# Unit 1's rotation on ScalarE and GpSimd, the feed-forward part in units 6 and 7, and the output projection over two units in one PSUM bank

### What is the reference?

```python
# per batch element: x (1024, 256); H = 16 heads, KD = VD = 64
xn = layernorm(x)
q, k, v = split(xn @ W_in.T + b_in)            # three times (16 heads, 1024, 64)
q, k = rope(q), rope(k)                        # y_lo = lo*cos + hi*sin; y_hi = hi*cos - lo*sin
att = softmax(causal(q @ k.T / 8))
a = (att @ v) @ W_out.T + b_out
xr = mu_r * xn + (1 - mu_r) * shifted(xn)      # shifted by one row
xk = mu_k * xn + (1 - mu_k) * shifted(xn)
f = sigmoid(xr @ W_r) * (relu(xk @ W_k) ** 2 @ W_v)
out = x + a + f
```

### Which lines change?

Unit 1's projections leave PSUM through ScalarE, which adds the bias (`lift`); Pool makes the four products with sine and cosine and both sums. In `beginning()` the second half of unit 1's projection stands among the maxima of unit 0 instead of behind them, and `bo` (the bias of the output projection) and `xb` stand behind the transposition of the maxima (`mt`) instead of ahead of it. In unit 0 the steps of the projections, of `hi` and `whi` and of `vproj` are those of every other unit. No part of the feed-forward quarters but the scaling and the mixing of quarter 0 is done ahead of unit 6: quarters 0 and 1 and the first product of 2 are in unit 6, the rest in unit 7, with the mixing cut in four events. The output projection adds the products of units u-1 and u in one bank, and VectorE adds the bank to the output once; y is kept in two buffers. The third run of warm-up products is 6 long instead of 10. `relu` and `gate` share the space of the weight buffers.

```diff
 FFN_IN_UNIT = {
-    0: ((2, "ffk", 0), (3, "ffr", 0), (7, "ffv", 0)),
-    NP - 3: ((0, "ffs", 1), (2, "ffx", 1)),
-    NP - 2: ((1, "ffk", 1), (3, "ffr", 1), (5, "ffv", 1), (7, "ffs", 2), (8, "ffx", 2)),
-    NP - 1: ((0, "ffk", 2), (3, "ffr", 2), (4, "ffv", 2), (5, "ffs", 3), (6, "ffx", 3), (8, "ffk", 3), (10, "ffr", 3), (11, "ffv", 3)),
+    NP - 2: ((0, "ffk", 0, 0), (1, "ffr", 0, 0), (2, "ffv", 0, 0), (3, "ffs", 1, 0)) + mixes(1, (4, 4, 5, 5)) +
+            ((6, "ffk", 1, 0), (7, "ffr", 1, 0), (8, "ffv", 1, 0), (8, "ffs", 2, 0)) + mixes(2, (9, 9, 10, 10)) + ((11, "ffk", 2, 0),),
+    NP - 1: ((0, "ffr", 2, 0), (2, "ffv", 2, 0), (3, "ffs", 3, 0)) + mixes(3, (4, 4, 5, 5)) + ((7, "ffk", 3, 0), (8, "ffr", 3, 0), (11, "ffv", 3, 0)),
 }
+MAX_COUNTS = {NP - 2: (0, 0, 0, 0, 4, 4, 4, 2, 2, 4, 4, 0)}
 MAX_COUNT = (0, 0, 0, 4, 2, 3, 4, 2, 2, 4, 3, 0)
...
# slot(u)
-        first_half, second_half = ((0, 1), (7, 8)) if u else ((4, 5), (8, 9))
+        for half, (first, second) in enumerate(((0, 1), (7, 8))):
...
-    work[2 if u else 0] += v_jobs[:1]
+    work[2] += v_jobs[:1]
-    work[11 if u else 1] += v_jobs[1:]
+    work[11] += v_jobs[1:] + [(kind, dict(f=f)) for s, kind, f, part in FFN_IN_UNIT.get(u, ()) if (s, kind) == (11, "ffk")]
+    if has_prev and (pu % 2 or not has_next):
+        for s, k in ((5, 2), (6, 3)):
+            work[s].append(("oproj", dict(k=k, u=pu, both=pu % 2 == 1)))
     if has_prev:
-        for s, k in ((5, 2), (6, 3)):
-            work[s].append(("oproj", dict(k=k, u=pu)))
         late[3] += [("sum", dict(half=1, u=pu)), ("norm", dict(half=1, u=pu))]
-    for s, k in ((9, 0), (10, 1)):
-        work[s].append(("oproj", dict(k=k, u=u)))
+    if u % 2:
+        for s, k in ((9, 0), (10, 1)):
+            work[s].append(("oproj", dict(k=k, u=u, both=True)))
...
# beginning()
-    ev += proj(0, 1)[1:] + [half_("radd", 0, 1), v(1), ("spread", {})] + mx(0, 8) + [v(2), ("bo", {})] + mx(8, 12) + [("ffs", dict(f=0))]
-    ev += mx(12, 16) + [v(3), half_("hi", 0, 1)] + mx(16, len(CHUNKS)) + [("mt", dict(u=0)), ("xb", {}), half_("lo", 0, 1)]
-    ev += proj(1, 1) + [half_("radd", 1, 1), ("wv", dict(u=2))] + weights_of(2)[1:2] + [half_("hi", 1, 1), half_("lo", 1, 1), ("ffx", dict(f=0))] + weights_of(2)[2:]
+    ev += [v(1)] + mx(0, 4) + [("spread", {})] + mx(4, 8) + lifted(1) + [half_("radd", 1, 1)] + mx(8, 12) + [v(2), ("ffs", dict(f=0))]
+    ev += mx(12, 16) + [v(3), half_("hi", 0, 1)] + mx(16, 20) + [("wv", dict(u=2)), half_("hi", 1, 1)] + weights_of(2)[1:2] + mx(20, len(CHUNKS))
+    ev += [("mt", dict(u=0)), ("bo", {}), ("xb", {}), half_("lo", 0, 1), half_("lo", 1, 1)] + [("ffx", dict(f=0, part=part)) for part in range(4)] + weights_of(2)[2:]
...
# TensorE
-                    ins = mm(g[:, D * k:D * k + D], y_sb[:, P * t:P * t + P], wo_sb[:, e.u, :], start=True, stop=True)
+                    for u in range(e.u - 1 if e.both else e.u, e.u + 1):
+                        ins = mm(g[:, D * k:D * k + D], y_sb[u % 2][:, P * t:P * t + P], wo_sb[:, u, :], start=u < e.u or not e.both, stop=u == e.u)
...
# ScalarE
+            def do_lift(e):
+                act.wait_ge(g_ready, e.job.after("g_ready"))
+                act.wait_ge(turns_in_0, 16 * N_PROJECTIONS[0])
+                A(lifted_of(e), g_ps[e.job.bank][:, :], ACT.Identity, bias=bqk_sb[:, e.u, e.part:e.part + 1]).then_inc(lifted, 1)
...
# GpSimd
+            def do_turn(e):
+                if e.u == 1:
+                    pool.wait_ge(lifted, e.before("lifted"))
+                    pool.wait_ge((turns_in_0, turns_in_1)[e.half], 16 * N_PROJECTIONS[e.half])
+                    pool.wait_ge(lo_ready, e.before("lo_ready"))
+                    turned = rope_of(e)
+                    cos, sin = (t[:, HALF * e.half:HALF * e.half + HALF] for t in (cos_sb, sin_sb))
+                    for into, turn in ((1, sin), (2, cos)) if e.part == 0 else ((0, cos), (3, sin)):
+                        tt(turned[:, into, :], lifted_of(e), turn, ALU.mult).then_inc(spun, 1)
...
```

More of the change, by code:

```diff
@@ L68, with __init__ @@
 FIRST_MAXIMA = [i for first, last in ((4, 8), (16, 20), (0, 4), (8, 16), (20, 24)) for i in range(first, last)]
-WARM_FIRST, WARM_NEXT = 14, 10
+WARM_FIRST, WARM_NEXT, WARM_LAST = 14, 10, 6
 class Event:
-    def __init__(self, kind, counted, counted_with, half=0, c=0, part=0, k=0, n=0, u=0, idx=0, f=0, cols=(0, HALF)):
+    def __init__(self, kind, counted, counted_with, half=0, c=0, part=0, k=0, n=0, u=0, idx=0, f=0, cols=(0, HALF), both=False):
         self.kind, self.counted, self.counted_with = kind, counted, counted_with
         self.cols = slice(*cols)
+        self.both = both
         self.half, self.c, self.part, self.k, self.n, self.u, self.idx, self.f = half, c, part, k, n, u, idx, f
@@ L89, in at_least, with mixes @@
     return max(count, 0)
+def mixes(f, steps):
+    return tuple((s, "ffx", f, part) for part, s in enumerate(steps))
 FFN_IN_UNIT = {
-    0: ((2, "ffk", 0), (3, "ffr", 0), (7, "ffv", 0)),
-    NP - 3: ((0, "ffs", 1), (2, "ffx", 1)),
-    NP - 2: ((1, "ffk", 1), (3, "ffr", 1), (5, "ffv", 1), (7, "ffs", 2), (8, "ffx", 2)),
-    NP - 1: ((0, "ffk", 2), (3, "ffr", 2), (4, "ffv", 2), (5, "ffs", 3), (6, "ffx", 3), (8, "ffk", 3), (10, "ffr", 3), (11, "ffv", 3)),
+    NP - 2: ((0, "ffk", 0, 0), (1, "ffr", 0, 0), (2, "ffv", 0, 0), (3, "ffs", 1, 0)) + mixes(1, (4, 4, 5, 5)) +
+            ((6, "ffk", 1, 0), (7, "ffr", 1, 0), (8, "ffv", 1, 0), (8, "ffs", 2, 0)) + mixes(2, (9, 9, 10, 10)) + ((11, "ffk", 2, 0),),
+    NP - 1: ((0, "ffr", 2, 0), (2, "ffv", 2, 0), (3, "ffs", 3, 0)) + mixes(3, (4, 4, 5, 5)) + ((7, "ffk", 3, 0), (8, "ffr", 3, 0), (11, "ffv", 3, 0)),
 }
+MAX_COUNTS = {NP - 2: (0, 0, 0, 0, 4, 4, 4, 2, 2, 4, 4, 0)}
 MAX_COUNT = (0, 0, 0, 4, 2, 3, 4, 2, 2, 4, 3, 0)
-assert sum(MAX_COUNT) == len(CHUNKS)
+assert all(sum(counts) == len(CHUNKS) for counts in (MAX_COUNT, *MAX_COUNTS.values()))
 ADDED_AT = [()] + [(s - 1,) for s in range(1, STEPS - 2)] + [(), (STEPS - 3, STEPS - 2)]
@@ L123, in slot @@
     if has_after_next:
-        first_half, second_half = ((0, 1), (7, 8)) if u else ((4, 5), (8, 9))
-        for half, (first, second) in enumerate((first_half, second_half)):
-            work[first].append(("proj", dict(half=half, part=0, u=nnu)))
-            work[second].append(("proj", dict(half=half, part=1, u=nnu)))
+        for half, (first, second) in enumerate(((0, 1), (7, 8))):
+            for part, s in enumerate((first, second)):
+                work[s] += [(kind, dict(half=half, part=part, u=nnu)) for kind in ("proj", "turn")]
             work[second + 1].append(("radd", dict(half=half, u=nnu)))
[L130 to L133, removed]
+        work[6].insert(0, ("hi", dict(half=0, u=nnu)))
+        work[6].insert(1, ("lo", dict(half=0, u=nnu)))
+        work[10].append(("hi", dict(half=1, u=nnu)))
         work[11].append(("lo", dict(half=1, u=nnu)))
@@ L136, in slot @@
         work[0].append(("wload", dict(u=u + 3)))
-        work[9 if u else 10].append(("whi", dict(u=u + 3)))
+        work[9].append(("whi", dict(u=u + 3)))
         last.append(("wlo", dict(u=u + 3)))
-    for s, kind, f in FFN_IN_UNIT.get(u, ()):
-        work[s].append((kind, dict(f=f)))
-    work[2 if u else 0] += v_jobs[:1]
+    for s, kind, f, part in FFN_IN_UNIT.get(u, ()):
+        if kind == "ffx" and s == 0:
+            work[s].insert(part, (kind, dict(f=f, part=part)))
+        elif kind != "ffk" or s < 11:
+            work[s].append((kind, dict(f=f, part=part)))
+    work[2] += v_jobs[:1]
     if has_next:
         work[11].append(("mt", dict(u=nu)))
-    work[11 if u else 1] += v_jobs[1:]
+    work[11] += v_jobs[1:] + [(kind, dict(f=f)) for s, kind, f, part in FFN_IN_UNIT.get(u, ()) if (s, kind) == (11, "ffk")]
     if u % 2 and u + 3 < NP:
@@ L168, in slot @@
     for s in range(STEPS):
-        count = MAX_COUNT[s] if has_next else 0
-        maxima = [("max", dict(idx=sum(MAX_COUNT[:s]) + k, u=nu)) for k in range(count)]
+        counts = MAX_COUNTS.get(u, MAX_COUNT) if has_next else [0] * STEPS
+        maxima = [("max", dict(idx=sum(counts[:s]) + k, u=nu)) for k in range(counts[s])]
         ev.append(("qk", dict(n=2 * s, u=u)))
@@ L189, in beginning @@
     half_ = lambda kind, half, u: (kind, dict(half=half, u=u))
-    proj = lambda half, u: [("proj", dict(half=half, part=part, u=u)) for part in range(2)]
+    part_ = lambda kind, half, u, part: (kind, dict(half=half, u=u, part=part))
     v = lambda k: ("vproj", dict(k=k, u=0))
@@ L193, in beginning @@
     warm = lambda n: [("warm", dict(n=n))]
+    each = lambda kind, half: [(kind, dict(half=half, c=c)) for c in range(CK)]
+    lifted = lambda half: [part_(kind, half, 1, part) for part in range(2) for kind in ("proj", "lift", "turn")]
     ev = [("exptable", {}), ("xload", dict(half=0)), ("xload", dict(half=1)), ("wload", dict(u=0)), ("turns", dict(half=0)), ("wvload", dict(u=0)),
@@ L196, in beginning @@
```

(75 more changed lines are left out.)

6 lines of the change are left out of this document (3 added, 3 removed).

### Where does the old version spend its time?

One profiled execution on the slowest core, in us unless ns is written; L12 is line 12 of the kernel. 1 busy time (PEld: TensorE's weight loads), 2 busy tenths in 40 slices (PEclk: granted clock), 3 DMA queues, 4 the chain that ended last, 5 costly groups with the idle time before them and its releaser, 6 DMA issues. The chain is left out here.

```text
span 397.2 us, 5567 instructions; the slowest of 8 cores (389.4 to 397.2 us)
## 1 busy us (share of the span) xinstructions
PE 354.2 (89%) x1710; PEld 242.7 (61%) x1710; DVE 245.6 (62%) x522; ACT 167.9 (42%) x324; POOL 218.0 (55%) x203
## 2 busy tenths in 40 slices
PE   3987857997799999999999999997999798979994
PEld 1675547665476567666666666674666564656562
DVE  3976753479647875696569567858595157602743
ACT  2341324543325444543454435453442455237651
POOL 5141624376638389838873896588438822655120
PEclk9998988999969999999999999999899899889999
DMA  7848406900088008701950194039101930000003
GB/s 213 221 135 193 101 1 144 201 2 2 1 194 179 0 1 189 159 0 11 233 128 3 30 226 91 0 68 229 25 0 11 230 78 0 1 2 1 2 0 106
DMA packets 17164, 33.86 MB, mean 85 GB/s; under 512 B 2800, under 2 KB 9968, under 8 KB 17136
## 3 DMA queue, kind: packets, MB, share of 16 engines
q1 hardware_dynamic: 17136, 33.51, 36.9%
HBM read 7.22 MB, written 1.05 MB: 21 GB/s over the span
## 5 line engine op out<-in xcount | busy, mean ns | idle before, releaser
L707 ACT ACTIVATE p_sb<-st_ps 128x512 f32<-128x512 f32 (+1 forms) x192 | 89.0, 488 | 117.1 <-PE st_ps L555 115.5
L951 POOL TENSOR_TENSOR acc<-acc,p_sb 128x1024 f32<-128x1024 f32 (+3 forms) x58 | 94.4, 1628 | 10.0 <-POOL acc L951 1.9
L929 POOL TENSOR_SCALAR_AFFINE_SELECT p_sb<-p_sb 128x256 f32<-128x256 f32 x64 | 31.5, 492 | 92.8 <-ACT p_sb L707 92.7
L554 PE MATMUL st_ps<-q,k 128*128 128x512 f32 (+1 forms) x192 | 75.1, 395 | 7.9 <-issue 4.6
L534 PE MATMUL g_ps<-k,q 128*128 128x256 f32 (+1 forms) x192 | 68.5, 392 | 9.5 <-DMA k<-parts 5.4
L570 PE MATMUL y_ps<-p_sb,v 128*64 128x512 f32 (+3 forms) x384 | 70.7, 502 | 0.7 <-POOL p_sb L929 0.7
L555 PE MATMUL st_ps<-q,k 65*128 65x512 f32 (+1 forms) x192 | 67.8, 357 | 0.0
L858 DVE TENSOR_REDUCE row_max_far<-g_ps 128x1 f32<-128x512 f32 x64 | 41.0, 682 | 31.3 <-PE g_ps L534 31.3
L554 PEld LDWEIGHTS st_ps<-q,k 128*128 128x128 f32 x192 | 37.1, 193 | 34.0 <-issue 22.5
L534 PEld LDWEIGHTS g_ps<-k,q 128*128 128x128 f32 x192 | 36.0, 193 | 22.6 <-DMA k<-parts 6.8
L570 PEld LDWEIGHTS y_ps<-p_sb,v 128*64 128x64 f32 x384 | 25.7, 138 | 36.7 <-issue 33.5
(11 more groups left out here) (84 smaller groups left out, 510.2 us busy)
## 6 DMA issues: line engine op xcount, KB each, us to landing
q<-parts SPq DMA_DIRECT2D x44, 256.0 KB, 6.0
k<-parts SPq DMA_DIRECT2D x44, 256.0 KB, 6.4
w_raw<-wqk SPq DMA_DIRECT2D x8, 256.0 KB, 7.3
out_acc<-x SPq DMA_DIRECT2D x2, 512.0 KB, 5.9
wv_raw<-wv SPq DMA_DIRECT2D x4, 256.0 KB, 6.6
wo_sb<-wo SPq DMA_DIRECT2D x1, 1024.0 KB, 8.7
q<-parts SPq DMA_DIRECT2D x8, 128.0 KB, 2.8
k<-parts SPq DMA_DIRECT2D x8, 128.0 KB, 2.7
```

Of the source, the lines that this page charges most:

```text
L554: mm(st, k1[s][:, h, P * j:P * j + P], q1[s][:, h, q], start=True, stop=False)
L707: A(probs(e), st_ps[e.n % 2][:, c0:HALF], ACT.Exp, scale=SCALE).then_inc(exp_done, 1)
L929: nc.gpsimd.affine_select(out=block_, in_=block_, compare_op=ALU.is_ge, fill=0.0, base=0, pattern=[[0, 2], [1, P]], channel_multiplier=-1) ...
L951: tt(a, a, pair(e.u, e.n, 0, HALF - c0), ALU.add).then_inc(acc_done, 1)
```

### How long did it take before?

| | before |
|---|---|
| time, median of 3 | 398.7 us |
| profiled execution: time / span of its slowest core | 398.93 us / 397.2 us |
| PE busy | 354.2 us (89%) |
| DVE busy | 245.6 us (62%) |
| ACT busy | 167.9 us (42%) |
| POOL busy | 218.0 us (55%) |
| granted TensorE clock, mean of the profiled core | 0.960 |
| mean of one 128x512 addition of the rotation on Pool (L921) | 1354 ns |
| mean of one 128x512 turning multiply on VectorE (L803) | 747 ns |
| first `qk` of unit 0 starts at | 55.63 us |

### Faster or slower?

Change in run time: -2.9%.

The kernel after takes 388.05 us, median of 5 runs, beside 398.77 us of the kernel before on the same chip; the ratio is 0.971 (95% interval 0.967 to 0.975).

A forecast was written before the change was run, and what follows sets the result against it. TensorE was taken to bound the kernel, busy for 354.2 of 397.2 us, leaving only idle time and clock to win. Sum: 398.7 - 11 (unit 0) + 5.4 (unit 6) + 1 (Pool) = 394.1 us, range 388.5 to 400.5.

The forecast's parts named there:

- Unit 0 ends about 11 us earlier: Unit 0: 6.9 us of TensorE work leaves, with 3 us of idleness and 1 us of clock given back.
- most of one wait: Unit 0: most of the 3.6 us wait for the low weights of v goes, as their product moves to step 2.
- 3 us of idleness and 1 us of clock given back: Unit 0: TensorE regains these as feed-forward jobs, output projections, VectorE's work for them and most of a wait go.
- 1 us charged for Pool's work ahead of unit 0: Ahead of unit 0: Pool's eight products and two more sums, about 13.5 us in a mostly idle stretch, cost 1 us.
- No change in units 1 to 5: Middle units: VectorE's halved additions are off the path; the sum has no term for these units.
- off the path: Middle units: VectorE's halved additions do not set the time there, so no gain was counted.
- Unit 6 pays 5.4 us, unit 7 nothing: Unit 6 gets 6.9 us back, 1.5 us of idleness filled; unit 7 gives one job, gets two output products.
- 1.5 us were to be filled: Unit 6: returning work fills 1.5 us of TensorE's idleness, which was 2.4 and 1.9 us in two stretches.
- The rival: Units 0 and 6: Pool delays of 5 us, other idleness kept, 6.9 us paid in full; about 403 us; slower: 0.15.
- its Pool branch: Rival's part: turning on Pool, bias additions behind it, holds up unit 1's operands and unit 0's cuts by 5 us.

### Why the prediction failed: a right direction for a wrong reason

The forecast was 394.1 us: 11 us gained in unit 0, 5.4 us paid in unit 6, 1 us paid ahead of unit 0, nothing elsewhere. The kernel took 388.05 us, a gain of 10.7 us. The main cause of the measured outcome is the new order of the start: unit 1's second half projected and turned ahead of the transposition of unit 0's maxima, and unit 0's jobs at the steps of every other unit. With that part alone on the kernel before, the ratio was 0.953 (0.946 to 0.960); with that part alone undone, it was 1.007 (1.003 to 1.011). The two other parts, the feed-forward move and the joint output projection, cost 7 us together on top of it, and with either of them undone the ratio was 0.953 and 0.947 instead of 0.971. No run moved the bias product, the number of warm-up products or the cut of the mixing by itself.

**"Unit 0 ends about 11 us earlier", because feed-forward and output projection leave it.** This is the step that failed: the forecast tied the gain to the work that leaves, and gave the new order of the start nothing but most of one wait, beside a cost of 1 us for its work on Pool. Unit 0 became 14.3 us shorter (51.3 to 36.9 us, median of the cores): 7.7 us of work at the full clock, 6.6 us of idleness and 0.3 us of clock. With those jobs out of unit 0 and the start as before, unit 0 still took 47.8 us: 6.2 us of work had left it, where 6.9 was forecast, but its idleness grew from 7.6 to 9.6 us and its loss to the clock from 2.6 to 3.8. With those jobs in and the new start, it took 41.2 us with no idleness at all. The jobs taken out of unit 0 while its waits stood gave 3.4 us, and the reordering alone 10. That the forecast had the sign of the whole change right is luck: the parts that it counted on cost time.

**3 us of idleness and 1 us of clock given back.** The idleness was 6.6 us (7.6 to 1.0), the clock 0.3 us in unit 0 and 3.0 us in unit 1. The forecast saw the wait of 3.6 us for the low weights of v and named rightly why it goes. It put the rest of the idleness down to VectorE's work for the jobs that leave, and left three waits of the kernel before in place (total, times, longest, us):

```profile
PE g_ps L587 <- DVE rope L803: 2.4, 1, 2.4
PE g_ps L534 <- DMA k<-parts: 2.3, 1, 2.3
...
PE st_ps L554 <- issue: 2.1, 1, 2.1
```

The second is for unit 1's operands (its projections on their way through the DMA), which were late because the second half of unit 1 stood behind the transposition; it went when only that order was new. The first is for the turn of a projection at step 8. VectorE was busy for 9.35 of the 10 us around it, but a third of that was one subtraction held up by Pool. It takes 1.2 us when Pool rests:

```profile
92.56 3.11 DVE L813 TENSOR_TENSOR parts<-rope,parts 128x1024 fp32r<-128x1024 f32 x1 [0.52 <-ACT parts L666]
```

```profile
92.20 2.39 POOL L951 TENSOR_TENSOR acc<-acc,p_sb 128x1024 f32<-128x1024 f32 x1
```

The rows are timelines (start, us, what). With the feed-forward jobs out of unit 0 and the old start this subtraction took 3.11 us again and TensorE waited 2.4 us again; the wait went when the steps of unit 0 were new. The collision need not go with it: on the profiled core of the kernel after the subtraction took 2.46 us, and TensorE waited 1.9 us for the maxima behind it. The third wait, already in the stage of unit 1, is between the transposition and unit 1's first scores, which by the code wait for the maxima to come back by DMA, with nothing else queued. In the kernel after a product of v stands behind the transposition and fills that time:

```profile
90.95 0.27 PE L561 MATMUL g_ps<-ident,row_max 128*16 128x128 f32 x1 [0.68 <-DVE row_max L893]
91.19 0.36 PE L537 MATMUL g_ps<-wv_hi,x_hi 128*128 128x256 f32 x1
...
92.77 1.59 PE L591 MATMUL y_ps<-p_sb,v 128*64 128x384 f32 x12
94.44 0.47 PE L575 MATMUL st_ps<-q,k 128*128 128x512 f32 x1
```

There is no gap from the transposition to the scores. With the old steps in unit 0 the gap of 2.10 us was there.

**1 us charged for Pool's work ahead of unit 0.** That stage became 3.1 us shorter instead (52.5 to 49.4), with its idleness as before (14.0 and 13.9 us): the bias product's 16 matmuls and four warm-up products left it and 12 of a projection came in. With unit 1 turned by VectorE in the same places the ratio was 0.967 (0.961 to 0.973) beside 0.971 for the whole change: the choice of engine does not show in the time of the slowest core, and by the cores' median span Pool was 2.7 us the better one. Pool's work ahead of unit 0 cost nothing.

**No change in units 1 to 5.** Unit 1 lost 3.0 us, though it got 1.9 us more work, a product of v from unit 0's steps among it: the gap behind unit 0's transposition had been followed by 6.8 us at half the clock (109.6 to 116.4 us of the profiled core). Unit 5 lost 3.0 us, because the mixing of quarter 1 left it; with the feed-forward part back in its old steps it took 42.0 us again. Units 1 and 3 would have been 1.5 us shorter still without the joint output projection. VectorE's halved additions were forecast to be off the path, and that is right: with all of them back, the kernel was faster, 380.67 us beside 400.81.

**Unit 6 pays 5.4 us, unit 7 nothing.** They paid 10.3 us together, 3.3 and 7.0. The work was sized rightly, 6.4 us more in the two units where 6.9 was forecast. (1.7 us of it count with unit 7, as the first product of quarter 2 stands behind the transposition that ends unit 6.) But 1.2 us of idleness were added where 1.5 us were to be filled, and 2.6 us of clock, which the forecast did not have. In unit 7 alone 4.2 us went to the clock, of which there was none before. All four kernels that had both parts lost 2.7 to 4.2 us there, and the four without one or both of them lost none, by the medians of the cores. (Medians of parts do not add up to that of the whole.) The rows of the kernel after show the spot at the end of unit 6. VectorE:

```profile
322.13 2.91 DVE L917 SCALAR_TENSOR_TENSOR out_acc<-wv_raw,out_acc 128x512 f32<-128x512 f32 x1
...
325.51 3.11 DVE L903 SCALAR_TENSOR_TENSOR mixed<-xT,omu_sb,mixed 128x256 f32<-128x256 f32 x2
328.54 0.55 DVE L893 CUSTOM_DVE_ANT_0 masked<-g_ps,mask_b 128x384 bf16<-128x384 f32 x1
```

Pool, and then TensorE, at the same time:

```profile
325.44 2.35 POOL L993 TENSOR_TENSOR acc<-acc,p_sb 128x1024 f32<-128x1024 f32 x1
```

```profile
326.09 0.28 PE L555 MATMUL g_ps<-k,q 128*128 128x256 f32 x1
329.15 1.41 PE L555 MATMUL g_ps<-k,q 128*128 128x384 f32 x2 [2.78 <-DVE row_max L893]
```

The addition of a quarter to the output, 0.69 us otherwise, took 2.91 us: it began 0.01 us behind a Pool addition of 2.37 us. Then two mixing operations of 0.48 us each took 3.11 us, because the first began just behind a Pool addition of 2.35 us. The maxima behind them came late, TensorE stood for 2.78 us, and then ran at half the clock for 10.3 us:

```profile
328.40:338.70 10.30, 8.66 (x25) 5.33 (x27) 4.13 (x15) 1.42 (x4) 4.56 (x4) 0.50 0.01 2
```

So it went on four of the eight cores. On the other four the addition to the output began just ahead of Pool's and took 0.69 us, and the wait of 2.78 us is not there. On them, and on two of the first four, the last two mixing operations began beside Pool's next addition, and the first product of quarter 2, right behind the transposition, waited 2.0 to 2.1 us for them. This is core 1 of the kernel after:

```profile
327.70 2.42 DVE L903 SCALAR_TENSOR_TENSOR mixed<-xT,omu_sb,mixed 128x256 f32<-128x256 f32 x2
```

```profile
330.26 3.75 PE L618 MATMUL g_ps<-mixed,wk_sb 128*128 128x256 f32 x8 [2.07 <-DVE mixed L903]
```

All eight cores had one of these waits or both, and all eight ran at half the clock beside them, for 3.4 to 10.2 us. The same holds for the 24 cores of the three other kernels with both parts. With the output projection once for each unit, the last two mixing operations met no Pool addition on any core, that product waited 0.5 us, and no core ran at half the clock there:

```profile
327.29 0.87 DVE L902 SCALAR_TENSOR_TENSOR mixed<-xT,omu_sb,mixed 128x256 f32<-128x256 f32 x2
```

That the collisions with Pool make these waits, and the waits the loss of clock, is read from the rows; no run moved the mixing or that product alone. The Trainium skill, "SBUF — State Buffer", section "SBUF: two separate sides", says that VectorE and GpSimd share one pair of ports, given to one of them for a whole instruction, also against a VectorE operation with two inputs in SBUF if GpSimd's instruction reads SBUF, and that the other is fully held. This case agrees: the 2.9 and 3.1 us above are, to within 0.15 us, a Pool addition's remainder plus the operations themselves. By that rule a mixing placed beside Pool's additions costs up to 2.4 us more than its own time, an estimate from the additions of 2.35 to 2.39 us above, which neither the forecast nor its rival had counted.

The rival (about 403 us, by Pool's late work and no filled idleness) has no support: its Pool branch did not happen. It had one thing right, that units 6 and 7 pay in full and more.

### What carries over to other kernels?

Before a stage is relieved of work, list the waits that end last in it: here 31 matmuls out of a stage gave 3.4 us while its waits stood, and reordering gave 10 us with the feed-forward jobs still in. Where one change has several parts, undo each by itself: the whole was worth 10.7 us, and the reordering alone some 18. Compare stages over all cores: here the profiled core showed one of two ways in which the same collision went. Keep a job that depends on nothing behind every product whose result must travel, and keep VectorE operations with two SBUF inputs ahead of the maxima away from Pool's long additions.

### What did the runs show of the hardware?

- A VectorE operation with two inputs in SBUF that begins while Pool works takes, to within 0.15 us, its own time plus what Pool's instruction has left. For the 128x1024 subtraction of the split, over the eight cores of the kernel before, the median is 1.2 us for the 64 that began with Pool at rest and 2.8 us for the 56 that began with over 0.5 us of a Pool instruction left; duration and what Pool had left correlate at 0.999. It goes the other way too: one cut on Pool, 0.4 to 0.5 us otherwise, took 1.39 us behind such a subtraction, and where VectorE's addition to the output began first, Pool's addition took 2.91 us instead of 2.37.
- Which of the two begins first can differ from core to core within one run of one program: at the end of unit 6 Pool did on four cores of the kernel after and VectorE on the other four.
- The granted clock fell to the lower of its two levels (0.50, 1.2 GHz) on all eight cores of the kernel after at the end of unit 6. Before or while it fell, TensorE stood twice within a few us: for 1.00 and 2.07 us on four cores, for 2.78 and 0.57 us on two, and for 2.78, up to 1.00 and 2.0 us on the last two. It stayed low for 3.4 us on two cores, 6.8 on four and 10.2 on two. A single hole of this size often cost no clock: in the kernel before, the one with the feed-forward part back and the one with the new start alone, 20 of 24 cores had one of 1.0 to 2.4 us 3 to 4 us behind the same transposition, and the clock fell there on four of the 24, for 3.4 us each.
- The additions of two units in one PSUM bank saved 14 of 32 additions of 0.69 us on VectorE and no time.
